# A transformer block on one core: fourth logits ahead of the fourth maximum logits, loads, biases, powers and the drain reordered

## The chip, the cores and the metric

The kernel runs on one core of one Trainium2 chip. The metric is the device time of one execution in microseconds (us), as the median of several runs. The engines are named as in the profile: PE (TensorE), DVE (VectorE), ACT (ScalarE), POOL (GpSimd) and SP (SyncE, which here only issues DMAs).

## The reference, cut to what matters

Cross attention with 32 heads of 8 columns, then a quantised feed-forward block (FFN), each after a layernorm and each added to its input. There are 32 sequences of 64 tokens, so 2048 rows of 256.

```
xn = layernorm(x)
q = rope((xn @ Wq) by head);  k, v = split(ctx @ Wkv) by head;  k = rope(k)
w = softmax(q k^T / sqrt(8));  x = x + (w v) @ Wout + bout
xq = clip(round(layernorm(x) / s1), -8, 7) * s1
h  = xq @ W1q^T + b1q;  hq = clip(round(relu(h) / s2), 0, 15) * s2
out = x + hq @ W2q^T + b2q
```

W1q and W2q are 4-bit roundings of the weights by their own maximum; b1q and b2q are biases rounded to multiples of s1*sw1 and s2*sw2.

## The kernel before

**Head of the kernel.** Queries, keys and values are computed for four groups of 512 rows. Queries and keys are turned by the rope tables, split into a high and a low float16 half, and stored to DRAM (`store_keys`, `store_queries`); from there they are loaded again, chunk by chunk (256 rows), in the layouts that the attention wants.

**The loop.** The attention runs in 16 tiles of 128 rows (two sequences each), one tile entering per step; `step(it, j)` is step 4*it + j. A tile passes through stages that lie one or more steps apart:
- step p: `max_logits` (L1236, matmul L1246), a cheap product of high halves in four groups of 8 heads. DVE takes each row's maximum (`reduces`, L965) and orders them (`by_head`).
- step p+1: PE transposes the maxima (L1316), ACT copies them (L626), and SP copies that row into the operand of the next stage (`max_row`, L347).
- step p+2: `logits` (L1294, matmul L1305), the exact product less the maximum, four groups again. ACT takes the exponential of each group (`exps`, L700) and its float16 high part (`high_probs`, L712); POOL takes the low part (`low_part`, L522).
- step p+3: `attend` (L1318, matmul L1328) in two halves; the second half waits for POOL's fourth low part of that tile. DVE divides by the row sums (`normalise`, L1009 and L1017), PE transposes (`o_transposes`, L1340), ACT copies (`oT_copy`, L720).
- step p+4: `out_project` (L1343, matmul L1351), and DVE's `residual` (L1028) and `moments` (L817).

The order on PE within a step is written by hand (L1355 to L1382): maximum logits 0, first half of attend, the maxima's transpose, logits 0, maximum logits 1, logits 1, maximum logits 2, second half of attend, logits 2, `out_project`, maximum logits 3, `o_transposes`, logits 3. Logits and maximum logits each cycle through two PSUM banks: logits group g waits for the exponentials of group g-2, maximum logits group g for the reduce of group g-2.

**SP's queue.** All loads and stores of the loop are issued by SP in one order (`loads`, L361, with the stores of later groups in `extras`, L349). Two chunks are loaded per iteration of four steps. A chunk takes 3 DMAs of keys and 3 of queries for the maximum logits (`load_max_k` L316, `load_max_q` L321) and 3 of keys and 6 of queries for the exact logits (`load_main_k` L326, `load_main_q` L331). `load_v` (L337) takes 2, a pair of tiles, and `max_row` 1. Chunk 2's maxima are needed by step 4, its exact operands by step 6; chunk 1's exact operands and tile 2's row by the first logits of step 4; chunk 3's by those of step 8.

**Side work in the loop.** DVE rounds the weights in steps 4 to 7 (L918), prepares the biases in steps 8 to 10 (`biases`, L898: part 0 has L901 to L905), and computes variances of the second layernorm in step 11. POOL adds bout to a tile per step (L528) and takes the power -1/2 of the variances (`rstd2`, L544). PARTS2 says which tiles each power covers: 8, 4 and 4.

**The drain.** After step 15 the last tiles are finished while the FFN starts (PE from L1438, DVE from L1140, ACT from L770). `normalised` and `quantised` make the FFN's input of 4 tiles; the first four are normalised by ACT in steps 14 and 15 (`first_normalised`, L686). `ffn1` (L1409) gives one of 8 hidden groups; ACT or DVE scale it (`hidden`; DVE the groups in BY_VECTOR of the first 512 rows), DVE clips pairs of them (`clip_hidden`), and `ffn2` (L1425) sums all eight. POOL adds a constant row to the residual (`add_constant`, L547), DVE adds the products (`finish`, L1119), SP stores.

```
def ffn2(n, i):
    if i == 0:
        pe.wait_ge(h_ok, FT // 2 * (n + 1))
```

## Time and profile before

| | us |
|---|---|
| median of 3 runs | 208.26 |
| lowest and highest run | 208.0, 210.82 |
| the profiled execution | 206.16 |
| its span, first to last instruction | 204.4 |
| PE busy | 165.4 (81%) |
| DVE busy | 162.6 (80%) |
| ACT busy | 152.2 (74%) |
| POOL busy | 146.9 (72%) |

Times of single instructions are from the profiled execution, counted from the start of its span; 1.76 us of its time lies around the span. In a timeline line, the bracket at the end is the idle time ahead of the instruction on its engine and what ended it. "SPq" is a DMA issue on SP. The loop's step 4 begins at 72.82 us and its last projection ahead of the drain at 147.08 us; the drain takes the rest.

### The profile page before, as it was taken

The page shows a single profiled execution, that of the slowest core. Times are in us where ns is not written, and L with a number is a line of the kernel's source. Part 1 is how long each engine was busy: PE and PEld are TensorE (multiplying, and loading weights), DVE is VectorE, ACT ScalarE, POOL GpSimd, SP SyncE. Part 2 cuts the span into 40 slices and gives each one's busy share as a digit, 9 for nine tenths or more (in the row PEclk, how much of TensorE's full clock was granted, in tenths as well). Part 3 has the DMA queues.
Part 4 walks back from the last instruction along what each step waited for, and adds up shares of the span by engine and source line. Part 5 has one row for each costly group of instructions (what it writes and reads, how often), then busy time and mean ns, then how long its engine had stood idle before and what let it go on. Part 6 is the DMA issues. An engine that isn't in the chain of part 4 may idle for free.

```text
span 204.4 us, 5543 instructions
## 1 busy us (share of the span) xinstructions
PE 165.4 (81%) x2082; PEld 111.5 (55%) x2082; DVE 162.6 (80%) x357; ACT 152.2 (74%) x256; POOL 146.9 (72%) x142
## 2 busy tenths in 40 slices
PE   0398989998567779999688899969878677989983
PEld 0154365454256467667565766747656444656562
DVE  1959999997988947898797789889757986999532
ACT  5975888669589746899595787987898856778840
POOL 6174697799889846988688588899789949187000
PEclk9999999999955557999997999999999999999999
DMA  5999999599999779989889397692620000021323
GB/s 94 329 385 368 230 253 252 165 170 193 265 267 274 134 184 222 214 215 196 166 226 174 79 202 146 154 165 79 146 55 8 0 3 0 0 67 39 103 83 126
DMA packets 32030, 32.85 MB, mean 161 GB/s; under 512 B 6284, under 2 KB 28964, under 8 KB 31844
## 3 DMA queue, kind: packets, MB, share of 16 engines
q1 hardware_dynamic: 31584, 32.26, 66.5%
q8 instruction: 17, 0.28, 0.7%
q10 hardware_dynamic: 420, 0.24, 0.4%
q14 instruction: 9, 0.07, 0.2%
HBM read 18.99 MB, written 8.39 MB: 134 GB/s over the span
## 4 chain that ended last, share of the span: by engine, by line
SPq 29%; PE 19%; DVE 16%; DMA 12%; POOL 9%; issue 7%; ACT 6%; ACTq 0%; DVEq 0%
SPq L334 7%; DMA qk<-q_scr 5%; DMA x_sb<-in_x 5%; SPq L323 5%; PE ps L1433 5%; SPq L318 4%; PE ps L1351 3%; SPq L328 3%; PE ps L1421 3%; SPq L297 3%; DVE qk L1081 2%; POOL rot_or_w L467 2%; PE ps L1305 2%; SPq L305 2%; DVE bnst L817 2%
## 5 line engine op out<-in xcount | busy, mean ns | idle before, releaser
L965 DVE TENSOR_REDUCE nmax<-ps 128x8 f32<-128x512 f32 x64 | 42.2, 686 | 8.3 <-PE ps L1246 7.8
L700 ACT ACTIVATE ctx_or_p<-ps 128x512 f32<-128x512 f32 x64 | 37.4, 585 | 14.7 <-PE ps L1305 14.4
L522 POOL TENSOR_TENSOR proj_or_probs<-ctx_or_p,proj_or_probs 128x512 f16<-128x512 f32 x32 | 37.7, 1194 | 10.5 <-ACT proj_or_probs L712 10.3
L522 POOL TENSOR_TENSOR prod_or_out<-ctx_or_p,prod_or_out 128x512 f16<-128x512 f32 x32 | 36.6, 1162 | 7.9 <-ACT prod_or_out L712 7.9
L1246 PE MATMUL ps<-qk,q_st 96*64 96x192 f16 (+2 forms) x416 | 28.5, 254 | 8.8 <-DVE nmax L965 6.3
L1305 PE MATMUL ps<-qk,k_st 97*64 97x192 f16 (+2 forms) x416 | 28.5, 255 | 2.4 <-DMA qk<-q_scr 2.0
L1246 PEld LDWEIGHTS ps<-qk,q_st 96*64 96x64 f16 x416 | 17.7, 121 | 16.9 <-issue 8.1
L467 POOL TENSOR_TENSOR rot_or_w<-prod_or_out 128x512 f32<-128x512 f32 x16 | 21.0, 1331 | 6.8 <-DVE prod_or_out L930 6.6
L763 ACT ACTIVATE trig_or_ffn<-ps,b1u,sc 128x512 bf16<-128x512 f32 x29 | 20.9, 776 | 5.3 <-PE ps L1421 5.3
L1305 PEld LDWEIGHTS ps<-qk,k_st 97*64 97x64 f16 x416 | 16.4, 118 | 8.5 <-issue 4.3
L712 ACT ACTIVATE prod_or_out<-ctx_or_p 128x512 f16<-128x512 f32 x32 | 20.2, 630 | 1.0
L712 ACT ACTIVATE proj_or_probs<-ctx_or_p 128x512 f16<-128x512 f32 x32 | 20.2, 630 | 1.0
L930 DVE TENSOR_TENSOR prod_or_out<-ps,trig_or_ffn 128x512 f32<-128x512 f32 x32 | 19.8, 679 | 0.0
L1351 PE MATMUL ps<-wo,o_buf 128*128 128x256 f32 x64 | 19.4, 429 | 0.0
L1433 PE MATMUL ps<-rot_or_w,trig_or_ffn 128*128 128x256 bf16 x128 | 16.1, 273 | 2.2 <-DVE trig_or_ffn L1112 2.2
L1208 PE MATMUL ps<-ctx_or_p,proj_w_or_b 128*128 128x512 f32 x16 | 9.6, 732 | 8.8 <-DMA proj_w_or_b<-in_wk 8.4
L1433 PEld LDWEIGHTS ps<-rot_or_w,trig_or_ffn 128*128 128x128 bf16 x128 | 12.2, 98 | 7.2 <-DVE trig_or_ffn L1112 3.9
L1217 PE MATMUL ps<-proj_or_probs,proj_w_or_b 128*128 128x512 f32 x32 | 15.2, 603 | 0.0
L1328 PE MATMUL ps<-xln_or_v,proj_or_probs 128*128 128x36 f16 x384 | 12.6, 181 | 3.0 <-POOL proj_or_probs L522 3.0
L1328 PE MATMUL ps<-xln_or_v,prod_or_out 128*128 128x36 f16 x384 | 12.5, 181 | 2.9 <-POOL prod_or_out L522 2.8
L1328 PEld LDWEIGHTS ps<-xln_or_v,prod_or_out 128*128 128x128 f16 x384 | 11.1, 97 | 5.7 <-POOL prod_or_out L522 2.9
L817 DVE BATCH_NORM_STATS2 bnst<-x_sb 128x6 f32<-128x256 f32 x32 | 12.3, 415 | 2.3 <-DMA x_sb<-in_x 2.2
(132 smaller groups left out, 322.2 us busy)
## 6 DMA issues: line engine op xcount, KB each, us to landing
k_scr<-hl_or_h SPq DMA_DIRECT2D x12, 256.0 KB, 4.6
k_st<-k_scr SPq DMA_DIRECT2D x16, 176.0 KB, 3.7
qk<-q_scr SPq DMA_DIRECT2D x32, 88.0 KB, 4.4
xln_or_v<-v_all SPq DMA_DIRECT2D x16, 144.0 KB, 3.8
qk<-in_w SPq DMA_DIRECT2D x4, 512.0 KB, 10.4
out_y<-prod_or_out SPq DMA_DIRECT2D x8, 256.0 KB, 2.1
x_sb<-in_x SPq DMA_DIRECT2D x1, 1536.0 KB, 9.7
qk<-qk SPq DMA_DIRECT2D x1, 1536.0 KB, 14.3
```

The costliest lines, as they stand in the source:

```text
L467: nc.gpsimd.tensor_tensor(rot[w][:, h * WIDE:(h + 1) * WIDE], prod[:, 2 * h, :], prod[:, 2 * h + 1, :], op).then_inc(rot_half, 1)
L522: nc.gpsimd.tensor_tensor(p_lo[ph % 2][:, cols], p32[:, g, :], p_hi[ph % 2][:, cols], ALU.subtract).then_inc(plo_ok, 1)
L700: nc.scalar.activation(p32[:, g, :], ps[:, 2 + g % 2, :], ACT.Exp, scale=SM_SCALE).then_inc(exp_ok, 1)
L712: nc.scalar.activation(p_hi[ph % 2][:, 512 * g:512 * g + 512], p32[:, g, :], ACT.Copy).then_inc(phi_ok, 1)
L763: nc.scalar.activation(hq[n % 2][:, f, :], ps[:, 1 + (FT * n + f) % H_BANKS, :], ACT.Identity, scale=UA[:, 0:1], bias=b1u[:, f:f + 1]).the ...
L930: ins = V.tensor_tensor(prod[:, 2 * h + eo, :], ps[:, 2 + 2 * w + eo, :], cs[:, trg, n * WIDE:(n + 1) * WIDE], ALU.mult)
L965: V.tensor_reduce(nmax[:, ph % 2, HG * g:HG * g + HG], ps[:, g % 2, :].rearrange("p (h k) -> p h k", k=SEQ), AX.X, ALU.max, negate=True).t ...
L1246: ins = T.matmul(ps[64 * s:64 * s + 64, g % 2, cols], q_st[b][0:KROWS, tr, c:c + SEQ], qk[0:KROWS, b, 1, heads, c:c + SEQ], start=True, st ...
L1305: ins = T.matmul(ps[64 * s:64 * s + 64, 2 + g % 2, cols], k_st[b][0:KROWS + 1, tr, c:c + SEQ], qk[0:KROWS + 1, b, 0, heads, c:c + SEQ], st ...
L1328: ins = T.matmul(av_out[:, hp, :], pr[ph % 2][:, hp * P:(hp + 1) * P], vmov[:, ph // 2, ph % 2, part, :, hp * 2 * VC:(hp + 1) * 2 * VC], s ...
L1351: ins = T.matmul(ps[:, 7, 0:DIM], oT[:, e, :, :].rearrange("p s q -> p (s q)"), wo[:, e, :], start=(e == 0), stop=(e == 1))
L1433: ins = T.matmul(out, hq[n % 2][:, f, i * P:(i + 1) * P], w2q[:, f, :], start=(f == 0), stop=(f == FT - 1))
```

## The change

In PE's step, logits 3 move ahead of maximum logits 3 and of `o_transposes`. On SP, the maxima of chunk 2 are issued ahead of the exact queries of chunk 1; the stores of key group 2 go from ahead of both to behind the values of tiles 2 and 3; the stores of query group 2 move behind the maxima of chunk 3; the stores of query group 3 go to the end of the first half of the next iteration. The biases take four parts, in steps 8, 9, 10 and 13. Powers and variances come in four parts of 4 tiles, two in the loop (power after POOL's steps 11 and 12) and two in the drain; POOL's loop is written out. In the drain, DVE's normalisation of tiles 4 to 7 is split around other work, DVE makes hidden groups 0, 1 and 5 instead of 1, 3 and 5, ACT's copies stand at other places, PE's last projection comes later, and `ffn2` waits for one pair of hidden groups at a time. Lines between @@ name the engine or function.

```diff
-    BIAS_STEPS = (8, 9, 10)
-    PARTS2 = ((0, 2 * WT), (2 * WT, 3 * WT), (3 * WT, TILES))
+    BIAS_STEPS = (8, 9, 10, 13)
+    PARTS2 = tuple((n * WT, n * WT + WT) for n in range(NWIDE))
     H_BANKS, Y_BANK = 3, 4
-    BY_VECTOR = (1, 3, 5)
+    BY_VECTOR = (0, 1, 5)
...
             def extras(p):
-                if p == 1:
-                    store_keys(2, 0)
-                    store_keys(2, 1)
-                if p == 2:
+                if p == 3:
                     store_queries(2)
-                if p == 3:
+                if p == 5:
                     store_queries(3)
                 if p in (4, 6):
                     store_keys(3, p // 2 - 2)
...
                 max_row(it, 2)
                 load_v(p + 2, 1)
+                if it == 0:
+                    store_keys(2, 0)
+                    store_keys(2, 1)
                 if it < TAIL - 1:
                     sp.wait_ge(s_ps, GROUPS * (p + 4))
                     load_max_k(chunk + 3, 1)
...
                 if it < TAIL - 1:
                     load_max_q(chunk + 3, 1)
+                    extras(p + 3)
                     load_main_k(chunk + 2, 0)
                     load_main_q(chunk + 2, 0)
-                extras(p + 3)
...
             load_v(0, 0)
-            extras(1)
+            sp.wait_ge(keys_ok[1], KEY_STORES)
+            sp.wait_ge(s_ps, 2 * GROUPS)
+            load_max_k(2, 0)
+            sp.wait_ge(queries_ok[1], QUERY_STORES)
+            load_max_q(2, 0)
             sp.wait_ge(zeros_ok, 6)
             load_main_q(1, 1)
-            sp.wait_ge(keys_ok[1], KEY_STORES)
-            sp.wait_ge(queries_ok[1], QUERY_STORES)
-            sp.wait_ge(s_ps, 2 * GROUPS)
-            load_max_k(2, 0)
-            load_max_q(2, 0)
...
@@ gpsimd @@
-            with pool.Fori(1, TAIL - 1) as it:
-                for j in range(4):
-                    low_part(*lagged(it, j, 2))
-                    add_bias(*lagged(it, j, 2))
...
-            for j in range(4):
-                low_part(*lagged(TAIL - 1, j, 2))
-                add_bias(*lagged(TAIL - 1, j, 2))
-                if j == 0:
-                    rstd2(0)
+            for it in range(1, TAIL):
+                for j in range(4):
+                    low_part(*lagged(it, j, 2))
+                    add_bias(*lagged(it, j, 2))
+                    if 4 * it + j in (11, 12):
+                        rstd2(4 * it + j - 11)
             low_part(TAIL - 1, 2)
             add_bias(TAIL - 1, 2)
             add_bias(TAIL - 1, 3)
             low_part(TAIL - 1, 3)
-            rstd2(1)
             pool.wait_ge(r2_ok, 1)
             add_constant(0)
+            rstd2(2)
             add_constant(1)
-            rstd2(2)
+            rstd2(3)
...
@@ scalar, hidden(n) @@
                     if n == 0 and f in BY_VECTOR:
-                        if f == 5:
-                            xqT_copy(1)
                         continue
...
-                    if n == 0 and f == 4:
+                    if n == 0 and f == 6:
+                        xqT_copy(1)
+                    if n == 0 and f == 7:
                         oT_copy(TAIL - 1, 3)
...
@@ scalar, last_exponents() @@
                     if g == 1:
                         xqT_copy(0)
-                    if g == 2:
                         oT_copy(TAIL - 1, 2)
...
@@ vector, biases(part) @@
                     link(V.reciprocal(IC12, C12))
+                elif part == 1:
                     V.tensor_scalar(b1i[:, :], b1[:, :], IC12[:, 0:1], -I32, ALU.mult, ALU.max)
                     link(V.tensor_scalar(b2i, b2[:, :], IC12[:, 1:2], -I32, ALU.mult, ALU.max))
-                elif part == 1:
+                elif part == 2:
...
@@ vector, weights(step) @@
-                if step == 11:
-                    variance_sums(3, *PARTS2[0], TILES + PARTS2[0][1])
-                    variance_scaled(3, *PARTS2[0])
-                    variance_done(3, *PARTS2[0], var2_ok)
-                if step == 13:
-                    norm2_factors(0)
+                if step in (10, 11):
+                    n = step - 10
+                    variance(3 + n, *PARTS2[n], TILES + PARTS2[n][1], var2_ok)
+                if step in (12, 13):
+                    norm2_factors(step - 12)
...
-            def normalised(n):
-                dve.wait_ge(rs_ok, n)
-                dve.wait_ge(xqb_ok, n - 1)
-                for i in range(WT):
+            def normalised(n, tiles=range(WT)):
+                dve.wait_ge(rs_ok, n + 1)
+                if n > 1:
+                    dve.wait_ge(xqb_ok, n - 1)
+                for i in tiles:
...
             last = TAIL - 1
+            normalised(1, (0, 1))
             quantised(0)
             normalise(last, 1)
             residual(last, 0)
             moments(last, 0)
+            normalised(1, (2,))
             constant_row()
-            normalised(1)
+            normalised(1, (3,))
             normalise(last, 2)
             residual(last, 1)
             moments(last, 1)
             constant_scaled()
+            hidden(0)
             quantised(1)
             hidden(1)
             residual(last, 2)
             moments(last, 2)
-            variance(4, *PARTS2[1], TILES + PARTS2[1][1], var2_ok)
-            clip_hidden(0, (0,))
-            hidden(3)
             normalise(last, 3)
             hidden(5)
-            clip_hidden(0, (2, 4, 6))
-            norm2_factors(1)
+            clip_hidden(0, (0, 2))
+            variance(5, *PARTS2[2], TILES + PARTS2[2][1], var2_ok)
+            clip_hidden(0, (4, 6))
+            norm2_factors(2)
             norm2(2)
             residual(last, 3)
             moments(last, 3)
-            variance(5, *PARTS2[2], 2 * TILES, var2_ok)
+            variance(6, *PARTS2[3], 2 * TILES, var2_ok)
             clip_hidden(1, (0, 2))
             finish(0, 0)
-            norm2_factors(2)
+            norm2_factors(3)
...
@@ tensor, step(it, j) @@
                 exponents(2)
                 if w:
                     out_project(*w)
+                exponents(3)
                 max_logits(it, j, 3)
                 if a:
                     o_transposes(*a)
-                exponents(3)
...
@@ tensor, ffn2(n, i) @@
-                if i == 0:
-                    pe.wait_ge(h_ok, FT // 2 * (n + 1))
...
                 for f in range(FT):
+                    if i == 0 and f % 2 == 0:
+                        pe.wait_ge(h_ok, FT // 2 * n + f // 2 + 1)
...
             ffn1(0, 2)
+            ffn1(0, 3)
             attend(last, 3, 1)
-            ffn1(0, 3)
             ffn1(0, 4)
-            o_transposes(last, 3)
             ffn1(0, 5)
             xq_transposes(1)
             ffn1(0, 6)
-            out_project(last, 3)
             ffn1(0, 7)
+            o_transposes(last, 3)
             for n in range(NWIDE):
                 for f in range(FT):
                     if n + 1 < NWIDE:
                         ffn1(n + 1, f)
+                    if (n, f) == (0, 1):
+                        out_project(last, 3)
```

## Rows read from the trace of the kernel before

**Rows 1.** Page, granted TensorE clock in 40 equal slices, tenths of full.

```profile
PEclk9999999999955557999997999999999999999999
```

**Rows 2.** Timeline of PE, one step (start us, us, engine, line, tiles, count [idle before]).

```profile
83.14 0.77 PE L1328 MATMUL ps<-xln_or_v,proj_or_probs 128*128 128x36 f16 x24 [0.35 <-POOL proj_or_probs L522]
...
84.18 1.13 PE L1351 MATMUL ps<-wo,o_buf 128*128 128x256 f32 x4
...
85.24 0.41 PE L1246 MATMUL ps<-qk,q_st 96*64 96x192 f16 x6
...
85.95 0.41 PE L1305 MATMUL ps<-qk,k_st 97*64 97x192 f16 x6
...
88.95 0.77 PE L1328 MATMUL ps<-xln_or_v,prod_or_out 128*128 128x36 f16 x24 [0.19 <-POOL prod_or_out L522]
```

**Rows 3.** Timeline of ACT, fourth exponents and their high part, same step.

```profile
86.41 0.60 ACT L700 ACTIVATE ctx_or_p<-ps 128x512 f32<-128x512 f32 x1 [0.71 <-PE ps L1305]
87.04 0.63 ACT L712 ACTIVATE prod_or_out<-ctx_or_p 128x512 f16<-128x512 f32 x1
```

**Rows 4.** Timeline of POOL, fourth low part of the same step.

```profile
87.74 1.15 POOL L522 TENSOR_TENSOR prod_or_out<-ctx_or_p,prod_or_out 128x512 f16<-128x512 f32 x1 [0.63 <-ACT prod_or_out L712]
```

**Rows 5.** Timeline of PE, where it stalls or slows in the loop.

```profile
72.82 0.64 PE L1246 MATMUL ps<-qk,q_st 96*64 96x192 f16 x6 [2.35 <-issue]
...
80.38 0.39 PE L1246 MATMUL ps<-qk,q_st 96*64 96x192 f16 x6
...
100.58 0.41 PE L1305 MATMUL ps<-qk,k_st 97*64 97x192 f16 x6 [1.54 <-DMA qk<-q_scr]
...
108.31 0.41 PE L1246 MATMUL ps<-qk,q_st 96*64 96x128 f16 x6 [1.57 <-DVE nmax L965]
...
109.70 2.00 PE L1351 MATMUL ps<-wo,o_buf 128*128 128x256 f32 x4
```

**Rows 6.** Timeline of SP, DMA issues around step 4 and step 8.

```profile
58.48 3.26 SPq L297 DMA_DIRECT2D k_scr<-hl_or_h  x4
...
61.78 4.43 SPq L334 DMA_DIRECT2D qk<-q_scr  x6
...
67.64 2.90 SPq L323 DMA_DIRECT2D q_st<-q_scr  x3
70.65 0.57 SPq L347 DMA_DIRECT2D qk<-mrow  x1
...
96.52 0.55 SPq L347 DMA_DIRECT2D qk<-mrow  x1
```

**Rows 7.** Windows: busy us per engine, granted clock, DMA share, GB/s.

```profile
70.00:75.00 5.00, 2.65 (x47) 1.93 (x47) 2.74 (x3) 1.76 (x4) 2.87 (x3) 0.50 0.56 129
...
85.00:90.00 5.00, 4.55 (x106) 3.34 (x104) 4.60 (x10) 4.13 (x10) 4.37 (x5) 1.00 1.03 258
```

**Rows 8.** Timeline of DVE, the long bias instruction of step 8.

```profile
106.27 1.26 DVE L905 TENSOR_SCALAR proj_w_or_b<-b,sc 128x256 f32<-128x256 f32 x1
```

**Rows 9.** Timeline of POOL, powers and low parts, from step 12 on.

```profile
134.04 1.65 POOL L544 TENSOR_TENSOR rstd<-ve,mhalf 128x8 f32<-128x8 f32 x1
...
153.34 4.84 POOL L522 TENSOR_TENSOR proj_or_probs<-ctx_or_p,proj_or_probs 128x512 f16<-128x512 f32 x4 [0.70 <-ACT proj_or_probs L712]
...
179.06 1.13 POOL L544 TENSOR_TENSOR rstd<-ve,mhalf 128x4 f32<-128x4 f32 x1 [4.48 <-DVE ve L841]
```

**Rows 10.** Timeline of DVE after the loop.

```profile
152.01 1.18 DVE L1092 TENSOR_SCALAR hl_or_h<-hl_or_h 128x1024 bf16<-128x1024 f32 x1 [2.15 <-ACT hl_or_h L690]
...
157.00 3.96 DVE L1081 TENSOR_SCALAR qk<-x_sb,mv,rs 128x256 f32<-128x256 f32 x4
160.89 0.34 DVE L1009 RECIPROCAL rden<-ps 128x32 f32<-128x32 f32 x1
...
174.65 1.38 DVE L1081 TENSOR_SCALAR hl_or_h<-x_sb,mv,rs 128x256 f32<-128x256 f32 x4
```

**Rows 11.** Timeline of PE, second FFN product of the last group.

```profile
197.27 3.67 PE L1433 MATMUL ps<-rot_or_w,trig_or_ffn 128*128 128x256 bf16 x32 [0.70 <-DVE trig_or_ffn L1112]
```

## Prediction

> **What bounds the kernel now.** I read four views in this order. The page's slices of granted clock come first [rows 1]: the reader is to see one long stretch at half clock, slices 12 to 15 of 5.11 us each and part of 16 (about 56 to 79 us), which is the lower of the two levels (1.2 and 2.4 GHz), and one short dip in slice 22 (107 to 112 us). Then the timeline of PE for one settled step, with those of ACT and POOL beside it [rows 2 to 4]. The step takes 88.95 - 83.14 = 5.81 us, and a ring sets it: second half of attend (83.14), logits 2, projection (84.18), maximum logits 3 (85.24), `o_transposes`, logits 3 (85.95), ACT's exponential (86.41, 0.60) and its copy (87.04, 0.63), POOL's low part (87.74, 1.15), and at 88.90 the next second half of attend may start. Both ACT and POOL stand idle before that last piece, 0.71 and 0.63 us. No engine is full: ACT works 5.81 - 0.71 = 5.10 us per step, POOL 5.81 - 0.63 = 5.18. Third, where PE stalls in the loop [rows 5] with SP's issues [rows 6] and the windows [rows 7]: step 4 starts 2.35 us late, step 8's first logits wait 1.54 us for a DMA, step 9 loses 1.57 us to a reduce that is late on DVE, and the projection behind it takes 2.00 us where 1.13 is usual. Last, the drain [rows 10 and 11], where DVE is the engine that the rest waits for.
>
> So the limits differ by stage: SP's queue and the DMA engines from 56 us to about step 9, the ring from step 10 to 13, ACT (which then also normalises four tiles) in steps 14 and 15, DVE and PE in the drain.
>
> **The change part by part.** The sum is made on the profiled execution (span 204.4, time 206.16 us).
>
> *Loads, steps 4 to 8.* Before, step 4's maximum logits wait for `load_max_q`, the last of whose issues ends at 67.64 + 2.90 = 70.54 and lands some 2.3 us later. Ahead of it in SP's queue stand four stores (3.26 us) and six exact loads (4.43 us) [rows 6]. With the maxima first, six issues of 0.57 from 58.5 on and 2.3 us to land put them there by about 65 us. Next late is PE itself: its idle began at 72.82 - 2.35 = 70.47, and logits 3 no longer end the step, so step 4 can begin at 69.8, 3.0 us earlier. Its first logits also need tile 2's row, issued at 70.65 before. The stores now stand behind that row, so it goes out at 70.65 - 3.26 = 67.4 at the latest and is there when wanted. The exact loads, put behind six others (some 3.4 us at 0.57 each), lose the stores (3.26) ahead of them and are hardly later. Does the gain last? Step 8's first logits wait for a row issued at 96.52, and the same DMAs stand ahead of it as before, now also query stores 3, which only came sooner before. The DMA share is 0.56 between 70 and 75 us and 1.03 between 85 and 90 [rows 7]: 0.44 x 5 = 2.2 us can be filled, the rest is full. What PE gains in steps 4 to 7 by the new order ends in the same wait. Bounds: 0 (another load is late) and -3.3; I take -2.8, near the 2.2 of DMA idle plus a part of the 0.8 between.
>
> *Biases and clock, steps 8 to 10.* Part 0 loses the 1.26 us instruction [rows 8], which is what makes the reduce late and stalls PE 1.57 us [rows 5]. It comes back in step 9, where part of it falls into DVE's waits; I take -1.3 + 0.3. The slow projection (0.87 over 1.13) follows that stall. A step at the lower clock takes 80.38 - 72.82 = 7.56, so 7.56 - 5.81 = 1.75 us more; the dip is shorter than a step. If it goes with the stall: -1.2 (bounds 0 and -1.75). Together -2.2, bounds +0.5 and -2.8. The part that moves to step 13 lies in a step that POOL sets (below) and costs nothing.
>
> *New order in the step.* Logits 3 start 85.95 - 85.24 = 0.71 us earlier. What they wait for, group 1's exponentials, is long done, and their operands are those of logits 0. The ring is then 5.10 us. Next late are POOL at 5.18, ACT at 5.10 and PE, whose own wait before attend is only 0.19 [rows 2]. With so many near it I take 5.4. Maximum logits 3 move back by one group, 0.41 us at most, so DVE's fourth reduce can be that late; DVE has just spent the same time on `residual`, so about 0.2 of it shows. Steps 10 and 11: 2 x -0.4 = -0.8, bounds +0.8 (0.41 per step) and -1.3 (5.18).
>
> *Powers, steps 12 to 15.* One power of 1.65 us is replaced by two of 1.13 in the loop [rows 9]: +0.6 on POOL, which then sets both steps. Four steps gain 0.4 each (-1.6), less 0.3 in steps 14 and 15, where ACT is full. Sum -0.7, bounds +1.0 and -2.0. POOL's written-out loop changes no instruction's work; I cost it at 0.
>
> *Drain.* DVE waits 2.15 us at 152.01; two tiles of `normalised(1)` go there, a third ahead of the constant row. The four took 3.96 us at 157.00, and the next `normalise` came only at 160.89 [rows 10]. One tile stays in front of it, so up to 3 us go; next late is attend's result, so I take -1.9. `ffn2` waiting per pair starts each group earlier; the last waits 0.70 [rows 11], and with the others I take -1.5 (bounds -0.5 and -2.5). Against it stands `norm2(2)`. Now POOL adds a constant ahead of the power and another behind it, so `norm2(2)` has POOL's work beside it. The same four instructions took 1.38 us at 174.65, with POOL idle for the 4.48 us up to 179.06, and 3.96 beside the low parts from 153.34 on [rows 9 and 10]. So it costs between 0 and 2.6; I take +0.9, as PE has the first group's products to do meanwhile. Sum -2.5, bounds +1.5 and -4.5.
>
> **Total:** -2.8 - 2.2 - 0.8 - 0.7 - 2.5 = -9.0, so 206.16 - 9.0 = 197.2 us for a profiled execution. The median shown is 208.26/206.16 = 1.010 times the profiled one, and this gives 199.2 us.
>
> **Rivals.**
> - *The loads take it back.* The DMA engines are at 1.03 before as after; a wait at step 6 or 8 for exact operands or a row, now behind 1 MB of key stores, replaces the one at step 4. For it: rows 7. Against it: the idle at 70 to 75 us. The 2.8 go, and 1.2 of the later terms, since the loads are then late for steps 10 and 12 too: 206.16 - 5.0 = 201.2, as a median 203.2.
> - *The port eats the drain.* The 3.96 against 1.38 [rows 10] comes again in `norm2(2)` and `norm2(3)`, 2 x 2.6 = 5.2 us, of which slack hides half; the drain gives nothing. 206.16 - 6.5 = 199.7, as a median 201.7. The Trainium skill, "SBUF — State Buffer", section "SBUF: two separate sides", states this as a rule: VectorE in a two-port mode and GpSimd share one port pair, and whoever comes second is blocked for the other's whole instruction. By that rule the time would be this rival's, where the forecast counts on slack to hide most of it; the trace agrees with the rule as far as 3.96 against 1.38 shows.
> - *The clock (slower).* PE starts its dense work at about 57 us and stays at half clock until 79 [rows 1]; the stalls at steps 8 and 9 are followed by a dip. If the waits for exact operands at steps 6 and 8 grow while PE has less to do per step, the low level returns in the loop. Each such step costs 1.75 us; from 9.0/1.75 = 5 of them on the kernel is slower than before. With eight: +14.0 - 9.0 = +5.0, 211.2, as a median 213.3. Against it: the change shortens the gaps that stand ahead of the dip.
>
> **How the numbers follow.** Forecast 0.62 (own range 196.0 to 202.5), loads 0.20, port 0.10, clock 0.08. A difference of 2%, 4.2 us, is about what a measurement of this kernel can tell from no change. Faster by over 2% means under 204.1: 0.60 of the forecast, 0.13 of the loads, 0.09 of the port, together 0.82. Within 2%: 0.02, 0.07, 0.01 and 0.02 of the clock, 0.12. Slower: 0.06. The range reaches from 195.5 (the drain's and the order's far bounds in part) to 205.0, which holds the first three cases and leaves the clock out.
>
> **What would show it.** Step 4's first maximum logits start near 70 us in a span that begins alike; step 8's first logits near 98 (before 100.58); no PE wait for DVE behind step 8 and full clock from 80 us on; steps 10 and 11 at 5.4 us and not 5.81, with ACT's wait before the fourth exponential gone; steps 12 and 13 near 6.3; the gap from the last loop projection to the first `ffn2` shorter by about 3 us, and `norm2(2)` between 1.4 and 4.0 us. The forecast is wrong if step 8's logits are still at 100 us, if the step stays at 5.81, or if slices at half clock appear behind the 16th slice.

## The result and the profile after

The changed kernel takes 218.2 us (median of 4 runs, 217.5 to 219.9) where the kernel before takes 208.1 beside it (4 runs): ratio 1.051 with the interval 1.042 to 1.060. Ratios, here and below, go by the executions in the faster of two states alone, so they aren't the quotients of the medians. The forecast was 199.2 us, range 195.5 to 205.0. It is 5% slower, not 4% faster. The profiled execution took 217.45 us, its span 215.0 (before: 204.4), so 10.6 us are to be found in the trace.

The granted clock of the changed kernel, as a whole line of the page:

```profile
PEclk9999999999855579999599696979799999999999
```

Against [rows 1], the half-clock stretch at the start is a little shorter, but slices 20, 23, 25, 27 and 29 (5.4 us each, 102 to 156 us) stand at 5, 6, 6, 7 and 7, where before there was one dip. Half clock behind the 16th slice is one of the signs that the prediction named for being wrong.

The timelines of PE, before and after, at the first projection behind the loop (start us, us, engine, line, tiles, count):

```profile
153.05 1.13 PE L1351 MATMUL ps<-wo,o_buf 128*128 128x256 f32 x4
```

```profile
165.92 1.13 PE L1348 MATMUL ps<-wo,o_buf 128*128 128x256 f32 x4
```

The loop ends 12.9 us later. From there to the end of the span it is 204.4 - 153.05 = 51.35 us before and 215.0 - 165.92 = 49.08 after: the drain gained 2.3 us, and all of the loss lies ahead of it. A step is counted here from its projection to the next step's. The projections of steps 10 and 13, before and after:

```profile
117.04 1.13 PE L1351 MATMUL ps<-wo,o_buf 128*128 128x256 f32 x4
...
134.49 1.13 PE L1351 MATMUL ps<-wo,o_buf 128*128 128x256 f32 x4
```

```profile
119.75 2.08 PE L1348 MATMUL ps<-wo,o_buf 128*128 128x256 f32 x4
...
146.38 1.13 PE L1348 MATMUL ps<-wo,o_buf 128*128 128x256 f32 x4
```

Steps 10 to 12 take 26.63 us where they took 17.45, so 9.2 of the 12.9 us are lost there; steps 5 to 7 lose 2.5. The prediction named steps 10 and 11 for its 5.4 us: they take 10.93 and 8.12, before 5.81 and 5.83. The mechanism is plainest in steps 5 to 7.

PE's timeline of the changed kernel in one settled step, the one that answers to [rows 2]:

```profile
89.97 1.13 PE L1348 MATMUL ps<-wo,o_buf 128*128 128x256 f32 x4
91.03 0.41 PE L1302 MATMUL ps<-qk,k_st 97*64 97x192 f16 x6
91.28 0.39 PE L1243 MATMUL ps<-qk,q_st 96*64 96x192 f16 x6
...
95.19 0.41 PE L1243 MATMUL ps<-qk,q_st 96*64 96x128 f16 x6 [1.19 <-DVE nmax L960]
...
96.58 1.13 PE L1348 MATMUL ps<-wo,o_buf 128*128 128x256 f32 x4
```

The step is 96.58 - 89.97 = 6.61 us and not 5.81. The wait for POOL ahead of attend is gone, as the prediction had it, and another one stands in its place: maximum logits 2 wait 1.19 us for a reduce (`nmax`, line 960). DVE and POOL in the same step:

```profile
91.71 0.69 DVE L960 TENSOR_REDUCE nmax<-ps 128x8 f32<-128x512 f32 x1
...
92.89 1.65 DVE L913 TENSOR_SCALAR rot_or_w<-trig_or_ffn 128x1024 bf16<-128x1024 f32 x1
94.45 1.88 DVE L960 TENSOR_REDUCE nmax<-ps 128x8 f32<-128x512 f32 x3
```

```profile
92.83 1.16 POOL L521 TENSOR_TENSOR proj_or_probs<-ctx_or_p,proj_or_probs 128x512 f16<-128x512 f32 x1 [0.25 <-ACT proj_or_probs L707]
93.94 1.18 POOL L527 TENSOR_TENSOR x_sb<-x_sb,bout 128x256 f32<-128x256 f32 x1
```

And the same two engines of the kernel before, with the first of its four roundings (step 4) ahead:

```profile
81.05 0.67 DVE L918 TENSOR_SCALAR rot_or_w<-trig_or_ffn 128x1024 bf16<-128x1024 f32 x1
...
92.68 0.81 DVE L918 TENSOR_SCALAR rot_or_w<-trig_or_ffn 128x1024 bf16<-128x1024 f32 x1
93.41 1.88 DVE L965 TENSOR_REDUCE nmax<-ps 128x8 f32<-128x512 f32 x3
```

```profile
81.92 1.16 POOL L522 TENSOR_TENSOR proj_or_probs<-ctx_or_p,proj_or_probs 128x512 f16<-128x512 f32 x1 [1.63 <-ACT proj_or_probs L712]
...
93.56 1.15 POOL L522 TENSOR_TENSOR proj_or_probs<-ctx_or_p,proj_or_probs 128x512 f16<-128x512 f32 x1 [0.62 <-ACT proj_or_probs L712]
94.67 0.73 POOL L528 TENSOR_TENSOR x_sb<-x_sb,bout 128x256 f32 x1
```

Before, the rounding of the weights (0.81 us) starts at 92.68, 0.26 us ahead of POOL's idle time of 0.62 us (92.94 to 93.56), and ends inside it. Where POOL is idle throughout (81.05, in a gap from 80.29 to 81.92), it takes 0.67 us, which is its own length. After, POOL's fourth low part comes sooner (that is what the edit does) and begins at 92.83, just ahead of the rounding, which then takes 1.65 us: it ends 0.55 us after the low part does, as before it ended 0.55 us after the third one. POOL's `add_bias` grows from 0.73 to 1.18 in turn. The reduces, which read PSUM, keep their length. The ring that sets the step now runs through DVE: reduce 0, maximum logits 2, attend, logits 2, projection, logits 3, maximum logits 3, reduce 3, `by_head`, `moments`, rounding, reduce 0.

Where DVE has many small operations behind `moments`, it is worse. DVE at the end of step 10 of the changed kernel, then what PE shows:

```profile
123.77 1.12 DVE L902 TENSOR_SCALAR b1i<-b1i 128x8 f32<-128x8 f32 x1
...
125.87 1.10 DVE L827 TENSOR_TENSOR mv<-mv 128x4 f32<-128x4 f32 x1
...
127.15 1.00 DVE L835 SCALAR_TENSOR_TENSOR ve<-mv,ve 128x4 f32<-128x4 f32 x1
```

```profile
128.81 0.55 PE L1243 MATMUL ps<-qk,q_st 96*64 96x128 f16 x6 [3.93 <-DVE nmax L960]
...
130.68 1.94 PE L1348 MATMUL ps<-wo,o_buf 128*128 128x256 f32 x4
```

Operations on 4 or 8 columns, 0.16 us for most, take 1.0 to 1.1 when they fall beside POOL; PE stands for 3.93 us, and the projection behind it runs at half clock (1.94 for 1.13). In the kernel before, the seven variance operations took 0.16 to 0.17 each.

### The profile page after: what moved, and what is told of

It is laid out like the page before. It is cut to its first block, busy times and chain, and to the rows that moved or that the text cites. A ratio compares the mean times of both kernels' runs of the same rounds, so it can differ in the third digit from the quotient of the medians.

```text
span 215.0 us, 5503 instructions
## 1 busy us (share of the span) xinstructions
PE 171.1 (80%) x2077; PEld 114.8 (53%) x2082; DVE 176.5 (82%) x365; ACT 154.5 (72%) x256; POOL 150.8 (70%) x143
## 4 chain that ended last, share of the span: by engine, by line
PE 36%; DVE 34%; DMA 10%; SPq 9%; issue 5%; POOL 5%; DVEq 0%
PE ps L1348 9%; PE ps L1302 7%; PE ps L1325 7%; DVE nmax L960 6%; PE ps L1243 6%; DMA x_sb<-in_x 4%; DVE bnst L811 4%; PE ps L1430 4%; DMA xln_or_v<-v_all 3%; DMA q_scr<-hl_or_h 2%; POOL rot_or_w L466 2%; DVE rot_or_w L913 2%; SPq L318 2%; PE ps L1418 2%; DVE qk L1076 2%
## 5 line engine op out<-in xcount | busy, mean ns | idle before, releaser
L521 POOL TENSOR_TENSOR prod_or_out<-ctx_or_p,prod_or_out 128x512 f16<-128x512 f32 x32 | 38.2, 1200 | 11.5 <-ACT prod_or_out L707 11.4
L1243 PE MATMUL ps<-qk,q_st 96*64 96x192 f16 (+2 forms) x416 | 29.6, 263 | 19.3 <-DVE nmax L960 16.2
L1302 PE MATMUL ps<-qk,k_st 97*64 97x192 f16 (+2 forms) x416 | 30.0, 267 | 2.8 <-issue 2.3
L1243 PEld LDWEIGHTS ps<-qk,q_st 96*64 96x64 f16 x416 | 18.2, 125 | 26.1 <-DVE nmax L960 19.0
L1302 PEld LDWEIGHTS ps<-qk,k_st 97*64 97x64 f16 x416 | 17.2, 124 | 12.1 <-issue 7.6
L1348 PE MATMUL ps<-wo,o_buf 128*128 128x256 f32 x64 | 23.2, 496 | 0.0
L1348 PEld LDWEIGHTS ps<-wo,o_buf 128*128 128x128 f32 x64 | 13.6, 234 | 4.8 <-issue 1.4
L1012 DVE TENSOR_TENSOR o_buf<-ps,rden 64x256 f32<-64x256 f32 x32 | 13.5, 422 | 0.8
```

Source lines behind the costliest of these rows:

```text
L521: nc.gpsimd.tensor_tensor(p_lo[ph % 2][:, cols], p32[:, g, :], p_hi[ph % 2][:, cols], ALU.subtract).then_inc(plo_ok, 1)
L1243: ins = T.matmul(ps[64 * s:64 * s + 64, g % 2, cols], q_st[b][0:KROWS, tr, c:c + SEQ], qk[0:KROWS, b, 1, heads, c:c + SEQ], start=True, st ...
L1302: ins = T.matmul(ps[64 * s:64 * s + 64, 2 + g % 2, cols], k_st[b][0:KROWS + 1, tr, c:c + SEQ], qk[0:KROWS + 1, b, 0, heads, c:c + SEQ], st ...
L1348: ins = T.matmul(ps[:, 7, 0:DIM], oT[:, e, :, :].rearrange("p s q -> p (s q)"), wo[:, e, :], start=(e == 0), stop=(e == 1))
```

## The experiments

Each ratio is against the kernel before, timed on the same chip beside the experiment; its own median there was 208.2 (experiments 1 to 4), 210.2 (5 to 8) and 209.8 us (9 to 12).

**1. The new order alone.** The kernel before with this edit only:

```diff
+                exponents(3)
                 max_logits(it, j, 3)
                 if a:
                     o_transposes(*a)
-                exponents(3)
```

> The kernel before with one edit: logits 3 ahead of maximum logits 3 and of the o-transposes. Theory (order and port): maximum logits 3 come 0.24 us later, which puts DVE's weight rounding of steps 4 to 7 beside a low part of POOL; the rounding then takes 1.6 us where it took 0.8, the next reduce 0 and maximum logits 2 are late, and attend's second half stands behind them in PE's order. Steps 5 to 7 take 6.6 us instead of 5.81 and the median rises to 212 to 219. Rival (loads and clock): the new order alone is harmless, the loss comes from the moved loads and stores or the spread side work; steps of 5.4 to 5.8 us and a median of 203 to 208.

Measured: 217.9 us, ratio 1.053 (1.041 to 1.065). Steps 5 to 7 take 6.59 to 6.60 us, as expected, PE's waits for `nmax` are 1.18 or 1.19 in each, and 3.01 and 2.76 at steps 9 and 12, behind the bias part and the variance. Steps 10 and 11 take 7.23 and 9.34 us. DVE's rounding of step 6 and two instructions of the bias part:

```profile
94.26 1.65 DVE L918 TENSOR_SCALAR rot_or_w<-trig_or_ffn 128x1024 bf16<-128x1024 f32 x1
...
107.46 1.11 DVE L901 TENSOR_TENSOR sc<-s,sc 128x2 f32<-128x2 f32 x1
...
109.50 1.30 DVE L905 TENSOR_SCALAR proj_w_or_b<-b,sc 128x256 f32<-128x256 f32 x1
```

This one moved call loses as much as the whole change. Not all of the loss is in the loop: its drain is 3.1 us longer too (see "What stays open").

**2. The changed kernel with the old order.** The same edit backwards, on the changed kernel.

> The changed kernel with PE's old order in the step, all else kept. Theory (order and port): the rounding is back at 0.8 us and the steps 5 to 7 at 5.81; what is left are the earlier start of step 4 and the drain that is 2.3 us shorter, so a median of 201 to 206. Rival (loads and clock): the median stays at 214 to 219.

Measured: 211.7 us, ratio 1.025 (1.014 to 1.036): 6.5 us better than the changed kernel, yet not below the kernel before. The roundings are back at 0.68 and 0.79 us, and steps 8, 9 and 12 take 5.81 or 5.82. Steps 5 to 7, of which that was expected, take 7.64, 6.80 and 6.45: PE waits 2.01 us at step 6 and 1.15 at step 8 for exact loads and a row, and the clock is down around step 6. It also waits 2.08 and 1.82 for DVE behind steps 10 and 13, where biases, variance and factors now stand:

```profile
118.66 1.13 DVE L828 TENSOR_SCALAR mv<-mv 128x4 f32<-128x4 f32 x1
...
119.89 0.57 DVE L835 SCALAR_TENSOR_TENSOR ve<-mv,ve 128x4 f32<-128x4 f32 x1
```

```profile
138.92 1.27 DVE L906 TENSOR_SCALAR proj_w_or_b<-proj_w_or_b 128x256 f32<-128x256 f32 x1
140.23 1.01 DVE L907 TENSOR_SCALAR b1u<-b1i 128x8 f32<-128x8 f32 x1
141.15 0.77 DVE L1062 TENSOR_SCALAR rs<-rstd,sc 128x4 f32<-128x4 f32 x1
```

So the rest of the change, without its order, costs too, and 201 to 206 was missed.

**3 and 4. What DVE waits for.** Both take the new order alone and change the rounding of the weights. In the first it covers 8 of 1024 columns; in the second it is a reduce over 512 columns of the same tensor. The weights of the FFN are left out in both (zeros from step 3 on).

```diff
+                cols = slice(half * 2 * WIDE, half * 2 * WIDE + 8)
                 V.tensor_scalar((w1q, w2q)[i].rearrange("p k n -> p (k n)")[:, cols], (w1f, w2f)[i][:, cols],
                                 ROUND, SMAX, ALU.subtract, ALU.min).then_inc(wu_ok[i], 1)
```

```diff
-                V.tensor_scalar((w1q, w2q)[i].rearrange("p k n -> p (k n)")[:, cols], (w1f, w2f)[i][:, cols],
-                                ROUND, SMAX, ALU.subtract, ALU.min).then_inc(wu_ok[i], 1)
+                V.tensor_reduce(wsum[:, 16 * i + 8 * half:16 * i + 8 * half + 8],
+                                (w1f, w2f)[i][:, half * 2 * WIDE:half * 2 * WIDE + WIDE].rearrange("p (a b) -> p a b", a=8),
+                                AX.X, ALU.max).then_inc(wu_ok[i], 1)
```

> The new order alone, and the four weight roundings of steps 4 to 7 work on 8 columns instead of 1024 (the FFN's weights are left out; its weight buffer is cleared in step 3). Theory (port): the instruction's own work is gone but its wait for POOL stays, so it still takes 0.9 to 1.2 us, many times what 8 columns need, and steps 5 to 7 take 6.1 to 6.3 us. Rival (DVE simply has too much work once the maxima come later): it takes 0.2 us and the steps fall to 5.2 to 5.5 us.

> The new order alone, and each weight rounding is replaced by a maximum over 512 columns of the same buffer, an instruction of the kind of the kernel's own reduces (0.69 us there; the FFN's weights are left out, as above). Theory (port): a reduce doesn't wait for POOL, it takes 0.7 us at the same place and steps 5 to 7 take 5.7 to 5.9 us. Rival (too much work on DVE): 0.7 us is nearly the work of the rounding alone (0.8), so the steps stay at 6.4 to 6.6 us.

DVE in a settled step, of the 8 columns and then of the reduce:

```profile
87.30 1.12 DVE L920 TENSOR_SCALAR rot_or_w<-trig_or_ffn 128x8 bf16<-128x8 f32 x1
```

```profile
87.62 0.67 DVE L920 TENSOR_REDUCE wsum<-trig_or_ffn 128x8 f32<-128x512 f32 x1
```

A hundred-and-twenty-eighth of the work takes 1.12 of the 1.65 us: most of that duration is waiting. A reduce of 512 columns, from SBUF too, takes 0.67 in the same place and waits for nothing. The steps are 6.06 and 5.62 us, each a little under what was expected (6.1 to 6.3, 5.7 to 5.9) and far from its rival's figure (5.2 to 5.5, 6.4 to 6.6). PE's projections, of the 8 columns and then of the reduce:

```profile
84.39 1.13 PE L1356 MATMUL ps<-wo,o_buf 128*128 128x256 f32 x4
...
90.45 1.13 PE L1356 MATMUL ps<-wo,o_buf 128*128 128x256 f32 x4
```

```profile
90.33 1.13 PE L1356 MATMUL ps<-wo,o_buf 128*128 128x256 f32 x4
...
95.95 1.13 PE L1356 MATMUL ps<-wo,o_buf 128*128 128x256 f32 x4
```

The three lengths close the sum of DVE's ring: 5.62 - 0.67 + 1.12 = 6.07, and with the full rounding, 5.62 - 0.67 + 1.65 = 6.60, which is what experiment 1 measured. A rounding that waits for nothing takes 0.67 too, so the same ring would be 5.62 with it. Their totals (one run each, 213.8 and 217.2 us) stay high: the waits of 3.0 us behind the bias part are there in both.

The Trainium skill, "SBUF — State Buffer", section "SBUF: two separate sides", states that VectorE in a two-port mode, or with two SBUF inputs against a GpSimd instruction that reads SBUF, and GpSimd take turns at one port pair for whole instructions. The 1.12 us on 8 columns agree: the instruction ends at 88.42, POOL's low part beside it at 88.39. The rule is the one that the prediction weighed for the drain; it decided in the loop.

**5. The loads alone.** The kernel before with SP's new order.

```diff
                     load_max_q(chunk + 3, 1)
+                    extras(p + 3)
                     load_main_k(chunk + 2, 0)
                     load_main_q(chunk + 2, 0)
-                extras(p + 3)
```

(and the maxima of chunk 2 ahead of the exact queries and the stores, before the loop.)

> The kernel before with SP's new order of loads and stores and nothing else. Theory (the moved loads pay the early gain back): step 4 starts 1.8 to 3 us earlier, then step 6 or step 8 waits 1.5 to 2.5 us more for exact operands or a row behind the key stores, as in the run with the order undone (2.01 us at step 6); median 207 to 211, ratio 0.99 to 1.015. Rival (the loads are a gain of their own that the order hid): the waits at steps 6 and 8 stay at 0.3 and 1.5 us and the median is 204.5 to 206.5.

Measured: 206.8 us, ratio 0.996 (0.992 to 1.001). Steps 5 to 7 run 1.5 us earlier (projection of step 7 at 94.31, before 95.81), and step 8 gives it back, PE's timeline:

```profile
100.07 0.41 PE L1304 MATMUL ps<-qk,k_st 97*64 97x192 f16 x6 [2.54 <-issue]
...
114.60 0.41 PE L1304 MATMUL ps<-qk,k_st 97*64 97x192 f16 x6 [1.98 <-issue]
```

Before, step 8's logits started at 100.58 [rows 5]: with 1.5 us in hand they start only 0.5 earlier, and a new wait comes at step 10. The row of step 8 is issued at 96.50 here, 96.52 before [rows 6].

**6. The biases spread over four steps.** On the kernel before, with the two instructions of `b1i` and `b2i` in a part of their own.

```diff
-    BIAS_STEPS = (8, 9, 10)
+    BIAS_STEPS = (8, 9, 10, 12)
```

> The kernel before with its biases in four parts, in steps 8, 9, 10 and 12 (12 is a step without other side work; the changed kernel has 13). Theory (port): a part that ends within 0.85 us of its start falls in POOL's idle time of the old order, so no small instruction waits over 0.6 us; the 1.57 us stall of step 9 goes, with the clock dip behind it; median 1.5 to 3 us under the kernel before. Rival (the clock dip has another cause, or the port catches the parts as in step 13 of the changed kernel): the sum stays within 1 us of before.

Measured: 210.8 us, ratio 1.018 (0.994 to 1.041), unclear. No instruction of the first part takes over 0.50 us and the wait of 1.57 at step 9 is gone. The time expected, 1.5 to 3 us under before, was missed. In place of that wait come 0.83 us at step 9 and 2.38 at step 10, for loads, and the clock still dips, now behind step 10:

```profile
113.91 0.64 PE L1306 MATMUL ps<-qk,k_st 97*64 97x192 f16 x6 [2.38 <-DMA qk<-q_scr]
```

**7. An order between the two.** On the kernel before: maximum logits 3, logits 3, `o_transposes`.

```diff
                 max_logits(it, j, 3)
+                exponents(3)
                 if a:
                     o_transposes(*a)
-                exponents(3)
```

> The kernel before with another order in the step: maximum logits 3, logits 3, then the o-transposes. The maxima stay where they were, logits 3 come 0.37 us earlier. Theory (what hurts is the delay of the maxima and the side work's place beside POOL): DVE's rounding stays at 0.8 to 1.0 us and the settled steps fall from 5.81 to 5.45 to 5.65 us; median 2 to 5 us under before. Rival (any earlier low part closes POOL's idle time over DVE's side work, whatever the maxima do): the rounding takes 1.3 us or more, steps of 5.8 to 6.3 us, median 208 to 213.

Measured: 211.4 us, ratio 1.020 (1.001 to 1.038), where 2 to 5 us less were expected. Two settled steps take 5.83 and 5.60 us, so the step can be shortened by 0.2; the rounding beside them varies (1.02, then 0.80). Then the loads are late at step 8 (2.04 us), and the bias part and the variance wait for POOL (PE waits of 1.82 and 1.51).

**8. The changed drain, most else undone.** The changed kernel with the old order, the old loads and the old powers and variances; biases at steps 8, 9, 10 and 12.

```diff
-    PARTS2 = tuple((n * WT, n * WT + WT) for n in range(NWIDE))
+    PARTS2 = ((0, 2 * WT), (2 * WT, 3 * WT), (3 * WT, TILES))
```

> The changed kernel with the step's order, SP's order, and powers and variances in the loop as before (8, 4 and 4 tiles); it keeps the new drain, and has the biases in steps 8, 9, 10 and 12. Theory: the loop is that of the biases run, the drain keeps the 2.3 us that it was shorter in the changed kernel (49.1 us from the last tile but three's projection to the end of the span, before 51.4); median 3.5 to 6 us under before. Rival (the drain's gain needs the two early powers): the drain takes 51 us or more and the median equals that of the biases run.

Measured: 205.6 us, ratio 0.978 (0.945 to 1.010), too wide to tell from none. The drain takes 49.3 us, as expected. The next three go from here.

**9. The drain alone.** The one before with the biases in three parts, at steps 8, 9 and 10, as in the kernel before.

> The kernel before with the new order of the drain alone: loads, biases, powers, variances and the step's order are those of before. Theory: the drain term of the prediction held (-2.5 forecast, 51.35 to 49.08 us in the changed kernel), so the gap from the last loop projection to the end is 48.8 to 49.6 us, out_projects in the loop start as before (147.1 within 0.5), and the time is the kernel before's less 1.8 to 2.6 us (ratio 0.987 to 0.992). Rival: the drain gained only because its start came late and DVE and POOL had caught up there; then the gap stays within 0.7 of 51.35 and the ratio at 0.997 or above.

Measured: 206.2 us, ratio 0.990 (0.982 to 0.998). PE's first projection behind the loop, in a span of 200.8:

```profile
151.67 1.13 PE L1347 MATMUL ps<-wo,o_buf 128*128 128x256 f32 x4
```

200.8 - 151.67 = 49.13 us, 2.2 under the 51.35 before. The loop itself ends 1.4 us sooner in this trace, which was not expected. The drain's gain is its own and doesn't hang on how late the loop ends: 49.1 us here, 49.1 in the changed kernel.

This trace also shows the bias part of the kernel before in another place in time. The instruction that took 1.26 us [rows 8] takes 0.35:

```profile
106.88 0.35 DVE L900 TENSOR_SCALAR proj_w_or_b<-b,sc 128x256 f32<-128x256 f32 x1
```

PE waits 0.52 us at step 9 and not 1.57. In its place PE waits 2.08 us at step 6 for a load, in the old order of loads. So which step a load or a small instruction is late in changes from one execution to the next, and where a single trace has such a wait proves less than the ratios do.

**10. The drain and the loads.** SP's new order on top of experiment 9, as in experiment 5.

> The one before, with SP's new order of loads and stores as well. Theory: loads alone moved steps 5 to 7 by 1.5 us and the waits at steps 8 and 10 gave it back (ratio 0.996), so here the loop ends 0 to 1 us sooner and the time is 0 to 1 us under that of the drain alone (ratio 0.982 to 0.992). Rival: the waits at steps 8 and 10 bring half clock into the loop, and the time is 1 to 3 us over that of the drain alone.

Measured: 206.6 us, ratio 0.995 (0.990 to 1.001), against 0.990 for the drain alone, timed beside it: no gain from the loads again, and the two can't be told apart. PE waits 2.63 us at step 6 and 1.08 at step 8 for loads, and 1.64 at step 9 for DVE.

**11. The drain, with the new order in steps 12 to 15 only.** There DVE has no rounding, bias part or variance behind `moments`.

```diff
+                if 4 * it + j >= 12:
+                    exponents(3)
                     max_logits(it, j, 3)
...
+                else:
+                    max_logits(it, j, 3)
```

> The drain alone, with the changed order of logits 3, maximum logits 3 and o_transposes in steps 12 to 15 only, where DVE has no rounding, bias part or variance. Theory: the order loses only where DVE's side work stands in its chain; DVE's work in these steps is 5.75 - 0.8 = 4.95 us, so each takes 5.2 to 5.8 us (5.81 before) and the time is 0 to 1.5 us under the drain alone; step 13, with its two factors behind POOL's power, may be no shorter. Rival: max logits 2 behind reduce 0 is late even so (ring of 5.8 or more), the steps take 5.9 to 6.5 us and the time is 1 to 3 us over the drain alone.

Measured: 204.3 us, ratio 0.984 (0.975 to 0.994). PE's projections of steps 12 to 15:

```profile
128.61 1.13 PE L1347 MATMUL ps<-wo,o_buf 128*128 128x256 f32 x4
...
134.02 1.13 PE L1347 MATMUL ps<-wo,o_buf 128*128 128x256 f32 x4
...
140.79 1.13 PE L1347 MATMUL ps<-wo,o_buf 128*128 128x256 f32 x4
...
146.02 1.13 PE L1347 MATMUL ps<-wo,o_buf 128*128 128x256 f32 x4
```

Steps 12 and 14 take 5.41 and 5.23 us, where experiment 9 has 5.81 and 5.82; step 13, behind POOL's power, is as long as before (6.77). This is the lowest ratio with a narrow interval of all. It is faster than the kernel before; over the drain alone its intervals overlap, and only the steps show the gain.

**12. The waits filled.** Experiment 1 with products of the identity, whose results nobody reads, put into PE's waits.

```diff
                 exponents(1)
+                for _ in range({5: 12, 6: 12, 7: 12, 8: 12, 9: 40, 10: 8, 11: 18, 12: 36}.get(4 * it + j, 0)):
+                    T.matmul(ps[:, 4, 0:P], ident16[:, :], ident16[:, :], start=True, stop=True)
                 max_logits(it, j, 2)
```

> The changed order alone (ratio 1.053, span 216.6, clock 0.887), with 128x128 products of the identity, whose results nobody reads, ahead of maximum logits 2 in steps 5 to 12: 12 in each of steps 5 to 8, 40, 8, 18 and 36 in steps 9 to 12, meant to be shorter than PE's waits there (1.2, 3.0, 0.8, 1.5 and 2.8 us). Theory: a good part of the loss is half clock behind the 3 us waits; filled, slices 20 to 28 stay at 9 and the time falls 2 to 5 us, to 213 to 216 with steps 5 to 7 still at 6.6. Rival: the clock costs nothing there because DVE sets the step, or falls for another reason: the time stays within 1 us of 217.9 or rises.

Measured: 214.95 us, ratio 1.039 (1.032 to 1.046), 3.0 us under experiment 1. The clock of the two, experiment 1 and then this one, by the page:

```profile
PEclk9999999999555569999967979699988887999999
```

```profile
PEclk9999999999755559999999999999988797999999
```

With the waits filled, the dips in slices 21 to 26 are gone; steps 5 to 7 are 6.6 us all the same, and steps 10 and 11 take 6.88 and 8.18. So of the 5.3% that the order costs, about 1.4 (3 us) are half clock behind DVE's long waits.

## Why the prediction was wrong

**The step that failed: "New order in the step".** It gave -0.8 us for steps 10 and 11, at 5.4 each, and nothing for steps 5 to 7; by the order alone steps 10 and 11 take 7.23 and 9.34, steps 5 to 7 lose 0.8 each, and the kernel is 5.3% slower. The first half of the step was right: POOL's ring did shorten, and the wait for POOL [rows 2] went. What was left out is the ring through DVE. The prediction listed who is next late as POOL, ACT and PE and never summed DVE. By experiment 4, whose reduce is as long as the rounding alone (0.67), its ring is 5.62 us. So 5.4 could not be had in steps 5 to 7, whatever the port does, and 0.2 us per step was all there was to win; where nothing stands behind `moments`, 5.41 and 5.23 were had (experiment 11). It priced the later fourth reduce at 0.2 us, and that is what it came later (91.71 in a step from 89.97, before 91.51 in one from 90.00); what it left out is what DVE does next.

**The port.** The prediction had the rule and applied it to `normalised` and `norm2` in the drain only [rows 10]. In the loop DVE's rounding ended just as POOL's work began. Moving POOL's piece forward by 0.7 us and DVE's back by 0.2 closed that gap, and a rounding of 0.67 us by itself, 0.81 before, became 1.65 (experiments 3 and 4: 1.12 on 8 columns, 0.67 for a reduce). A ring of 5.62 us becomes 6.60, where 5.81 was the step. In steps 10 and 11 the same falls on the bias parts and the variance. With the clock kept up by filled waits (experiment 12) they still take 6.88 and 8.18 us, for 7.23 and 9.34 without and 5.81 and 5.83 before, so most of what they lose is the ring and not the clock.

**Loads, -2.8.** Step 4 starts 1.8 us earlier, not 3.0 (71.00 for 72.82), with no wait of PE ahead of it, and the gain is given back at steps 8 and 10 (experiment 5, 0.996). Step 8's first logits start at 101.33 in the changed kernel, where 98 was forecast and 100 was to show it wrong. This is the first rival's mechanism, "the loads take it back", with a size of nearly all: SP's queue and not the engine order sets step 8, as its row is issued at 95.84 in the changed kernel, for 96.52 before [rows 6] and 96.50 in experiment 5, whose step 7 runs 1.5 us earlier.

**Biases and clock, -2.2.** The stall of 1.57 us is an arrival time more than a cost: without it the loads of steps 9 and 10 are late by 0.83 and 2.38 (experiment 6), and the dip moves with the wait; and with the biases left as they were the stall came to 0.52 us in experiment 9. That the part moved to step 13 "costs nothing" was wrong: 1.27 and 1.01 us beside POOL's work, 0.77 for the factors behind it, and a PE wait of 1.8 (experiment 2).

**Powers, -0.7.** Steps 12 and 13 were to take 6.3 us and take 7.58 and 7.26. The sum looked at POOL alone. What was spread with the powers is the variance, two sets of small DVE operations in steps 10 and 11 for one in step 11, each at risk of POOL: 2.08 us of PE's wait in experiment 2. How much the powers cost apart from that was not run by itself.

**Drain, -2.5.** Right in its sum: -2.3 in the changed kernel, -2.2 alone (experiment 9). All of it lies ahead of the first `ffn2`, which comes 24.7 us behind step 15's projection for 27.0 before; 3 was forecast. Behind it the time is 30.2 us for 30.3, so that what waiting per pair gained there went into `norm2(2)`, or was nothing; the parts weren't run apart. DVE's 2 tiles of `normalised(1)` fell where it had waited, and `norm2(2)` (2.56) came out between the ends 1.4 and 4.0:

```profile
163.00 1.98 DVE L1076 TENSOR_SCALAR qk<-x_sb,mv,rs 128x256 f32<-128x256 f32 x2
...
171.97 0.36 DVE L1004 RECIPROCAL rden<-ps 128x32 f32<-128x32 f32 x1 [0.71 <-PE ps L1325]
...
185.28 2.56 DVE L1076 TENSOR_SCALAR hl_or_h<-x_sb,mv,rs 128x256 f32<-128x256 f32 x4
```

`normalise` (171.97) waits for PE now and not for DVE's own queue, as said.

**The slower rival** was the clock, at 0.08, by waits for exact operands. Half clock did come, but behind DVE's waits and as a consequence, with some 3 us by experiment 12. The mechanism that decided had no rival of its own.

**What stays open.** In experiments 1, 4 and 12 the drain, unchanged in code, is 3 us longer than before (54.5, 54.3 and 54.6 for 51.35). Windows of the kernel before and of experiment 1, from the first projection behind the loop to the end (us, busy time of PE, its weight loads, DVE, ACT and POOL, clock, DMA share, GB/s):

```profile
153.05:204.40 51.35, 40.93 (x384) 27.94 (x382) 37.65 (x82) 33.82 (x51) 26.02 (x28) 1.00 0.13 43
```

```profile
162.14:216.60 54.46, 44.24 (x379) 30.39 (x382) 37.15 (x81) 33.59 (x50) 25.71 (x28) 0.91 0.12 40
```

PE is busy 3.3 us longer for the same work, and the clock is 0.91 for 1.00. The low clock is not one level: in windows of 3 us it is 0.67 from 160 to 163, 0.55 from 172 to 175 and 0.58 from 181 to 184 us, and 1.00 from 175 to 181, so short stretches at half clock and full clock between them. The kernel before has waits of PE of 1.77 and 2.24 us there too, and no dip. The new order alone doesn't bring it: experiment 3 has that order and a drain of 51.4 us at 0.98. What lowers the clock there was not tested. So some 3 of the 12 us by which experiment 1's span is longer aren't explained by DVE's ring. The changed kernel, with its own drain, has no slice under 9 behind its 29th.

## What to carry to other kernels

When a change shortens the ring that sets a step, sum every other engine's work and every other ring before giving the new step a length, above all the ring that the moved piece is put into. Two engines that hold each other up can look independent because one works in the other's idle time. Here moving one by 0.7 us and the other by 0.2 made an operation of 0.67 us take 1.65, and one on 8 columns lost as much as one on 1024. A step's side work belongs where its neighbour is idle, and a new order pays first in the steps that have none (5.2 to 5.4 us in place of 5.8 in experiment 11).

## What was not expected of the hardware

An operation of 4 or 8 columns, 0.16 us in the kernel before, takes 1.0 to 1.1 us beside POOL's `low_part` of 1.16; a reduce over 512 columns, or one that reads PSUM, doesn't wait (experiment 4, and the 1.88 us of three reduces before and after). The clock is down in the slices behind single waits of 3 to 4 us, but also behind shorter ones (1.57 us before, 1.82 in experiment 2), and not behind others (1.77 and 2.24 us in the drain of the kernel before), and 128x128 products of the identity, 36 of them in 2.17 us, were enough to hold it (experiment 12).
